# The second layer's first two batches prepared inside the experts' stage

## What was changed

The experts' tiles come in 16 runs instead of 8: first up to eight tiles of each expert, then the rest of each. All rows of batches 0 and 1 lie in the first eight tiles of their expert. The table is made with one tile to a partition (two columns for 136 tiles), turned by TensorE and copied into one row; each token's final row in `rows_out` is now worked out in the experts' stage, in four pieces. Four of the eight fills at the ends of the experts' rows go to ScalarE's queue, and the scatters of batch 14 are issued from an earlier slot.

In the experts' stage, from pair 36 on, the engines gather, add and normalise the rows of batches 0 and 1, turn both, project queries, keys and values of batch 0, split and write the parts, and stack groups 0 and 1 (of four), one transfer to a pair of tiles on each of SyncE's and ScalarE's queues. Layer one starts at slot 0; it uses the two sets of stacks in the other order, because the first expert weights lie in the stack that batch 0 used.

```diff
-    FIRST_STACK = FIRST_TURN + len(turns) + 2
+    FIRST_STACK = FIRST_PART + PARTS4 * len(weights4)
+    GATHER, ROWS, FACTORS, NORMALISE = (38, 46), (36, 51), (45, 60), (42, 57)
+    XNT, KEYS, QUERIES, VALUES = (43, 58), 45, 47, 49
+    SPLIT, PARTS_OUT, STACK = (49, 47), (52, 50), (53, 52)
...
+        def stack_early(eng, j, which):
+            if j == STACK[which]:
+                eng.wait_ge(parts_out[which], 16)
+                eng.wait_ge(stack_set, 3)
+            if 0 <= j - STACK[which] < STACK_DMAS:
+                g, n = divmod(j - STACK[which], STACK_DMAS // 2)
+                stack_part(eng, (q_stack, k_stack)[which], scratch, g, which, n, stacked[g])
...
+            def gather(b, k):                        # GpSimd
+                if k == 0:
+                    pool.wait_ge(slot_step, SLOT_STEPS)
+                    if b == 0:
+                        for lane in range(LANES):
+                            pool.wait_ge(stored[lane], 16 * len(range(lane, FIRST_TILES * NE // PAIR, LANES)))
...
+                nc.gpsimd.indirect_dma_start(out=chosen_rows[:, k, :], out_offset=None, in_=dram["rows_out"][0:FIRST_TILES * NE].rearrange("j n e -> (j n) e"),
...
+                if early_turn(j) is not None:        # TensorE, in expert_rows(j)
+                    kind, b, half = early_turn(j)
+                    bank = y_bank[j % 2][:, BOTH:2 * BOTH]
+                    if kind == "xnT":
+                        pe.wait_ge(xn_ready, b + 1)
+                    elif half == 0:
+                        pe.wait_ge(y_ready, XNT[0] + 2)
+                    if kind in ("q", "k"):
+                        nc.tensor.matmul(bank, wqk[:, "qk".index(kind), :], xnT[:, half * S // 2:(half + 1) * S // 2], start=True, stop=True)
...
# VectorE, after the additions of pair j
+                    if 0 <= j - FIRST_SLOTS < 2 + 2 * CHUNKS_OF_SLOTS:
+                        final_slots(j - FIRST_SLOTS)
...
+                    for b in range(2):
+                        if 0 <= j - ROWS[b] < TT:
+                            first_rows(b, j - ROWS[b])
+                        if j == NORMALISE[b]:
+                            first_normalise(b)
+                    for which in range(2):
+                        if 0 <= j - SPLIT[which] < 2:
+                            first_split(which, j - SPLIT[which])
+                    if 0 <= j - (NJ - 3) < 2:
+                        clear_queries(j - (NJ - 3))
...
# layer zero: scatters of batch NB - 2
+    POOL_WORK += [("scatter", k, F + 39 + max(0, k - 2), {NB - 2}) for k in range(2 * 2 * TT)]
...
# layer zero: the table
-            after(nc.vector.tensor_tensor(passed[:, :, :], tile_no[:, :].unsqueeze(2).broadcast_to([P, NJ, NE]),
-                                          wide(ends[:, :], NJ), ALU.is_ge))
+            after(nc.vector.tensor_tensor(passed[:, :, :], tile_no[:, :].unsqueeze(2).broadcast_to([P, TC, RUNS]),
+                                          wide(ends[:, :], TC), ALU.is_ge))
...
-            after(nc.vector.tensor_copy(m["slots"][:, :], slots_f[:, :]))
...
# layer one
-    SP_WORK += [("first_queries", g, (-4, -2, 1, 7)[g]) for g in range(G)]
+    SP_WORK += [("first_queries", g, 3 * (g - 2)) for g in range(2, G)]
...
-    FIRST, LAST = -30, QUADS * (NB - 1) + F + 41
+    FIRST, LAST = 0, QUADS * (NB - 1) + F + 41
```

More of the change, by code:

```diff
@@ L90, in stack_parts, with stack_part @@
                 copy(0, PARTS - 1, 0, 1)
+def stack_part(eng, stack, scratch, g, which, n, stacked):
+    half, i = divmod(n, PARTS) if n < 2 * PARTS else (1, PARTS)
+    slots = g * HG + 2 * half
+    blocks = 1 if i == PARTS else PARTS if half == 0 or i < PARTS - 1 else PARTS - 1
+    row = 0 if i == PARTS else HALF * half + SLAB * i
+    part = PARTS - 1 if i == PARTS else i if which == 0 else 0
+    step = 0 if which == 0 else 1
+    eng.dma_start(stack[row:row + blocks * D, slots:slots + 2, :].rearrange("p h t -> p (h t)"),
+                  bass.AP(scratch.tensor, (which * PARTS + part) * P * S + slots * S, [[step * P * S, blocks], [H * S, D], [1, 2 * S]])
+                  ).then_inc(stacked, 16)
 def stack_max(sp, stack, rowmaxT, g, max_rows):
@@ L208 @@
 PAIR = 2
+FIRST_TILES = 8
+RUNS = 2 * NE
 LANES = 4
@@ L307, in layer_zero @@
                   ("first_bias", 0, 1),
-                  ("factors2", 0, F + 24)] + [("scatter", k, F + 40 + k) for k in range(2 * 2 * TT)]
+                  ("factors2", 0, F + 24)] + [("scatter", k, F + 40 + k, set(range(NB)) - {NB - 2}) for k in range(2 * 2 * TT)]
+    POOL_WORK += [("scatter", k, F + 39 + max(0, k - 2), {NB - 2}) for k in range(2 * 2 * TT)]
     SP_WORK = [("max_out", g, 4 * g + 7) for g in range(G)] + [("parts", 0, -11), ("parts", 1, -9)]
@@ L488, in _ @@
             sp.wait_ge(table, len(WIDTH) + 3)
[L489 to L492, removed]
+            for e in range(NE // 2):
+                fill_end(sp, e)
             sp.wait_ge(filled, 16 * (NE + spare_tiles(NB)))
@@ L848, in _ @@
                         counted(b)
+            pe.wait_ge(table, TABLE_MADE)
+            pe.wait_ge(oT_ready, NB * G)
+            for k in range(2 * TC):
+                last = nc.tensor.transpose(pv_bank[0:1, k * P:(k + 1) * P], tile_of[:, k:k + 1], ident[:, :])
+            last.then_inc(tiles_turned, 1)
         @block.scalar
@@ L960, in _ @@
                         ratios(b)
+            act.wait_ge(table, len(WIDTH) + 3)
+            for e in range(NE // 2, NE):
+                fill_end(act, e)
         @block.vector
@@ L1190, in _ @@
             after(nc.vector.tensor_scalar(tiles[:, :], tiles[:, :], 1.5 * 2.0 ** 23, 1.5 * 2.0 ** 23, ALU.add, ALU.subtract))
-            after(nc.vector.tensor_tensor(by_expert[:, :, :], upto[:, :, :], wide(tiles[:, :], NE), ALU.mult))
-            after(nc.vector.tensor_reduce(ends[:, :], by_expert[:, :, :], X_AXIS, ALU.add))
-            after(nc.vector.tensor_tensor(passed[:, :, :], tile_no[:, :].unsqueeze(2).broadcast_to([P, NJ, NE]),
-                                          wide(ends[:, :], NJ), ALU.is_ge))
+            after(nc.vector.tensor_scalar(lengths[:, 0:NE], tiles[:, :], float(FIRST_TILES), None, ALU.min))
@@ new lines, in _ @@
+            after(nc.vector.tensor_tensor(lengths[:, NE:RUNS], tiles[:, :], lengths[:, 0:NE], ALU.subtract))
+            after(nc.vector.tensor_tensor(by_run[:, :, :], upto[:, :, :], wide(lengths[:, :], RUNS), ALU.mult))
+            after(nc.vector.tensor_reduce(ends[:, :], by_run[:, :, :], X_AXIS, ALU.add))
+            after(nc.vector.tensor_tensor(starts[:, :], ends[:, :], lengths[:, :], ALU.subtract))
+            after(nc.vector.tensor_tensor(passed[:, :, :], tile_no[:, :].unsqueeze(2).broadcast_to([P, TC, RUNS]),
+                                          wide(ends[:, :], TC), ALU.is_ge))
@@ L1195, in _ @@
             after(nc.vector.tensor_reduce(expert_f[:, :], passed[:, :, :], X_AXIS, ALU.add))
-            after(nc.vector.tensor_tensor(passed[:, :, :], passed[:, :, :], wide(tiles[:, :], NJ), ALU.mult))
+            later = passed[:, :, NE - 1]
+            after(nc.vector.scalar_tensor_tensor(row_f[:, :], later, float(FIRST_TILES), tile_no[:, :], ALU.mult, ALU.add))
+            after(nc.vector.scalar_tensor_tensor(expert_f[:, :], later, -float(NE), expert_f[:, :], ALU.mult, ALU.add))
+            after(nc.vector.tensor_tensor(passed[:, :, :], passed[:, :, :], wide(lengths[:, :], TC), ALU.mult))
@@ L1202, in _ @@
[L1202 to L1209, removed]
@@ L1236, in experts @@
         w4 = sb("fp4_w", [P, len(weights4), HID])
+        free = w4[:, :, :].rearrange("p k n -> p (k n)")
+        qk_f = [free[:, 0:S], sb("k_f", [P, S])]
+        qk_parts = [free[:, S + which * PARTS * S // 2:S + (which + 1) * PARTS * S // 2].bitcast(BF16).rearrange("p (a n) -> p a n", a=PARTS)
+                    for which in range(2)]
         fp4_tmp = {"scales": sb("fp4_scales", [P, 4, HID // BLOCK]), "quotient": sb("fp4_quotient", [P, HID]),
@@ L1245, in experts @@
         fp4_scaled, fp4_sized, fp4_rounded = sem("fp4_scaled"), sem("fp4_sized"), sem("fp4_rounded")
+        slot_step, queries_cleared = sem("slot_step"), sem("queries_cleared")
+        gathered, row_step, added = [sem(f"gathered{i}") for i in range(TT)], sem("row_step"), sem("added")
+        stats_done, ln_step, xn_ready, slot_copied, combined = (
+            m[n] for n in ("stats_done", "ln_step", "xn_ready", "slot_copied", "combined"))
+        split_step, parts_out, stacked = m["split_step"], m["parts_out"], m["stacked"]
         stack_set, w1_copied = sem("stack_set"), sem("w1_copied")
@@ L1256, in turn_of, with early_turn, parts_of @@
             return j - FIRST_TURN if 0 <= j - FIRST_TURN < len(turns) else None
+        def early_turn(j):
+            for b in range(2):
+                if j - XNT[b] in range(2):
+                    return "xnT", b, j - XNT[b]
+            for kind, at0 in (("k", KEYS), ("q", QUERIES), ("v", VALUES)):
+                if j - at0 in range(2):
```

(154 more changed lines are left out.)

192 lines of the change are left out of this document (81 added, 111 removed).

## What the kernel has to compute

```python
x = x + L0_attn(layernorm(x))   # causal, 16 heads of 8, with biases and an output projection
x = x + L0_ffn(layernorm(x))    # 8 experts, top 2
x = x + L1_attn(layernorm(x))   # 16 heads, no mask
x = x + L1_ffn(layernorm(x))    # gated, 352 wide, operands rounded blockwise to FP4

# L0_ffn
gate_probs = softmax(x @ Wg + bg)
topk_probs, topk_idx = top_k(gate_probs, 2)
weights = one_hot(topk_idx) . (topk_probs / sum(topk_probs))
h = gelu(einsum('bsd,edf->bsef', x, W1) + b1)
y = einsum('bsef,efd->bsed', h, W2) + b2
out = einsum('bsed,bse->bsd', y, weights)
# L1_attn
q, k, v = (heads(x @ w) for w in (w_Q, w_K, w_V))
out = softmax(q @ k.T / sqrt(8)) @ v
```

## Baseline

| | before |
|---|---|
| median of 3 runs | 2241.28 us |
| profiled execution, its own time | 2242.28 us |
| profiled execution, span | 2240.6 us |
| TensorE (PE) busy | 1976.3 us, 88% |
| VectorE (DVE) busy | 1621.2 us, 72% |
| ScalarE (ACT) busy | 1429.5 us, 64% |
| GpSimd (POOL) busy | 1135.3 us, 51% |

### One profiled run, no edit

How to read it: one execution, slowest core, us unless ns; L and a number is a source line. 1 busy time by engine, 2 the same in 40 slices (tenths; PEclk the granted TensorE clock), 3 DMA queues, 4 the chain that set the end, 5 groups by cost and what they waited for, 6 DMA issues and landing times.

```text
span 2240.6 us, 48473 instructions
## 1 busy us (share of the span) xinstructions
PE 1976.3 (88%) x14043; PEld 998.4 (45%) x14043; DVE 1621.2 (72%) x4318; ACT 1429.5 (64%) x3359; POOL 1135.3 (51%) x1891
## 2 busy tenths in 40 slices
PE   4999999999999939999738989999988999998995
PEld 1555555455555429999712223333333333333333
DVE  7887888887888743332256788888888888878855
ACT  1666766666666625555416777777777777777774
POOL 7334745637464263333255566566665666654221
PEclk7999999999999969999958999999999999999998
DMA  3342322223232112222222221222222112211100
GB/s 91 92 133 74 97 81 86 87 75 96 78 97 76 45 68 77 72 68 69 59 72 74 68 67 55 65 62 62 61 65 65 59 61 63 65 57 55 56 6 14
DMA packets 144101, 155.35 MB, mean 69 GB/s; under 512 B 32160, under 2 KB 111712, under 8 KB 143584
## 3 DMA queue, kind: packets, MB, share of 16 engines
q1 hardware_dynamic: 132064, 131.71, 19.4%
q0 software_dynamic: 8192, 16.79, 2.7%
q10 hardware_dynamic: 3584, 3.75, 0.6%
HBM read 102.87 MB, written 47.71 MB: 67 GB/s over the span
## 4 chain that ended last, share of the span: by engine, by line
PE 25%; DVE 16%; issue 4%; ACT 2%; POOL 2%; DMA 1%; ACTq 0%; SPq 0%; DVEq 0%; POOLq 0%
DVE l_rowmax L2142 9%; PE bank L1834 6%; PE bank L1822 6%; PE pair L1811 3%; PE bank L1908 2%; PE bank L1881 2%; PE pair L1888 2%; PE bank L1848 1%; DVE l_hq L154 1%; DVE l_stats L2234 1%; DVE l_hq L177 1%; PE pair L1867 1%; PE bank L1898 1%; ACT l_probs L2009 1%; ACT l_xn L2083 1%
## 5 line engine op out<-in xcount | busy, mean ns | idle before, releaser
L2142 DVE TENSOR_REDUCE l_rowmax<-pair 128x2 f32<-128x1024 f32 x512 | 597.3, 1217 | 142.7 <-PE pair L1811 142.7
L2009 ACT ACTIVATE l_probs<-bank 128x512 f32<-128x512 f32 x1024 | 554.2, 601 | 86.1 <-PE bank L1822 79.0
L980 DVE CUSTOM_DVE_ANT_0 pair<-pair,mask_rows_q 128x512 f32<-128x512 f32 (+3 forms) x1024 | 476.6, 519 | 81.7 <-PE pair L698 75.6
L862 ACT ACTIVATE l_probs<-bank 128x256 f32<-128x256 f32 (+3 forms) x769 | 307.5, 443 | 109.0 <-PE bank L712 105.3
L1822 PE MATMUL bank<-q_stack,k_stack 128*128 128x512 bf16 x1024 | 321.1, 389 | 18.5 <-ACT l_probs L2009 12.7
L698 PE MATMUL pair<-k_stack,q_stack 96*128 96x512 bf16 (+3 forms) x1024 | 315.0, 312 | 23.7 <-DVE l_rowmax L980 15.5
L1834 PE MATMUL bank<-l_probs,v_aug 128*32 128x512 f32 x2048 | 277.8, 614 | 2.5 <-ACT l_oT L2066 2.4
L1811 PE MATMUL pair<-k_stack,q_stack 64*128 64x512 bf16 x1024 | 177.5, 393 | 91.0 <-DVE l_rowmax L2142 70.2
L710 PE MATMUL bank<-q_stack,k_stack 128*128 128x256 bf16 (+3 forms) x769 | 232.5, 307 | 0.2
L724 PE MATMUL bank<-l_probs,v_aug 128*32 128x512 f32 (+3 forms) x2048 | 192.3, 448 | 20.2 <-ACT l_probs L862 17.5
L1822 PEld LDWEIGHTS bank<-q_stack,k_stack 128*128 128x128 bf16 x1024 | 75.1, 97 | 246.7 <-ACT l_probs L2009 137.4
(11 more groups left out here) (328 smaller groups left out, 3437.6 us busy)
## 6 DMA issues: line engine op xcount, KB each, us to landing
q_stack<-scratch SPq DMA_DIRECT2D x192, 96.0 KB
k_stack<-scratch SPq DMA_DIRECT2D x180, 96.0 KB
q_stack<-scratch SPq DMA_DIRECT2D x320, 48.0 KB
k_stack<-scratch SPq DMA_DIRECT2D x300, 48.0 KB
scratch<-l_q_parts SPq DMA_DIRECT2D x32, 384.0 KB, 2.6
scratch<-l_k_parts SPq DMA_DIRECT2D x30, 384.0 KB, 2.6
experts_rows<-rows_in SPq DMA_DIRECT2D x136, 64.0 KB, 1.8
rows_out<-experts_y SPq DMA_DIRECT2D x68, 128.0 KB, 1.8
```

Of the source, the lines that this page charges most:

```text
L862: nc.scalar.activation(probs[:, (a * HG + j) % PSLOTS, c0:S], bank[:, c0:S], ACT.Exp, scale=SCALE).then_inc(t_read, 1)
L980: nc.vector.tensor_tensor_reduce(scores, scores, m["mask_rows_q"][:, S - keys(t):S], 1.0, LOWEST, ALU.add, ALU.max, rowmax[:, g % 2, c:c + ...
L2009: nc.scalar.activation(probs[:, (a * HG + j) % PSLOTS, :], bank[:, :], ACT.Exp, scale=SCALE).then_inc(t_read, 1)
L2142: nc.vector.tensor_reduce(largest, banks[:, :].rearrange("p (k n) -> p k n", k=2), X_AXIS, ALU.max).then_inc(s_read, 1)
```

## A guess before measuring

TensorE is never idle for long in the experts' stage, then has next to nothing to do while batch 0 is prepared. Sum: -38.9 - 2.5 - 1.5 + 4.6 + 1 = -37.3 us, so 2204 us, range 2195 to 2214.

## Timing with the edit

Run time went down by 1.6%.

The kernel takes 2205.34 us, the median of 4 runs (2203.53 to 2205.64); the kernel before, timed beside it, 2238.70 us (2234.65 to 2245.76). The ratio of the two kernels' runs is 0.984, 95% interval 0.9821 to 0.9858. Of 2238.70 us that is 36 us less, between 32 and 40; the two medians alone lie 33.4 us apart. The forecast was 2204 us, 2195 to 2214.

A forecast was written before the change was run, and what follows sets the result against it.

The forecast's parts named there:

- the forecast term: Between experts' stage and second layer: scores start about when GpSimd's first copy starts now, 1149.6 - 1110.7 = 38.9 us saved.
- The price in the experts' stage: On TensorE's full stretch: early transposes, projections and values for two batches cost 4.6 us, and perhaps 1 us of waits.
- The head: End of layer zero: routing table loses its long operations and one batch's scatters start earlier, 2.5 us saved.
- Layer one's first slots: Second layer's first slots lose batch 1's statistics and normalising, 1.5 us saved.
- The way to the other side: Experts' stage: VectorE's and GpSimd's waits stall some twenty pairs over 2 us each, giving 2245 us; chance of slower 0.02.

## Looking back

### Why the prediction was right

**Main cause.** The preparation of the second layer's batch 0 stood alone between two stages: 41.3 us passed from the experts' last addition to the first score. With the change 2.4 us pass. That is -38.9 us, the forecast term to a tenth. The term came so close because it set the new start of the scores where GpSimd's first copy started: both wait for the same thing, the end of the experts' stage, 2.4 us after the last addition in either kernel. With the early work undone and the table, tile order and scatters of the change kept, the stretch was 41.2 us and the time that of before (2241.73 against 2242.26 us, ratio 1.000). With only the stacking put back behind the experts, the first score came 8.45 us later and waited for the stacked queries, at 2209.68 us. So it is the emptied stretch that pays, and what is left in it shows up in the start of the scores. How much of such a late start reaches the end is less sure: of 7.7 us (8.45 less the 0.7 by which the experts' stage became shorter) the medians show 4.3. The mean granted clock, 0.953 before and 0.961 after, is no second cause: taking 42 us at 0.55, the first line below, out of the 2240.6 us at 0.953 leaves a mean of 0.961.

Busy times before (stretch, total, then PE, PEld, DVE, ACT and POOL busy in us with instruction counts, granted clock, DMA share, GB/s):

```profile
1108.00:1150.00 42.00, 5.28 (x10) 2.02 (x12) 13.95 (x31) 1.78 (x3) 22.25 (x29) 0.55 0.22 61
1150.00:1174.00 24.00, 15.92 (x58) 5.35 (x55) 22.45 (x27) 3.68 (x6) 15.97 (x24) 0.64 0.26 77
```

and after:

```profile
1111.00:1114.00 3.00, 0.61 (x4) 0.14 (x4) 0.30 (x1) 0.00 (x0) 0.00 (x0) 1.00 0.15 44
1114.00:1137.00 23.00, 14.77 (x44) 3.13 (x45) 21.79 (x20) 2.71 (x4) 8.47 (x14) 0.55 0.23 64
```

In the first stretch of before the busiest engine, GpSimd, works 22.25 of 42 us: it is a chain of steps that wait for each other. The second stretch of each, the ten slots of maxima alone, has VectorE busy for 22.45 of 24 and 21.79 of 23 us. TensorE comes out of the experts at a granted clock of 1.00, and its first four matmuls take 0.61 us where before they took 1.03; but VectorE sets the pace from there on, and TensorE's granted clock has a mean of 0.55 in the next 23 us.

**The price in the experts' stage.** The forecast was 4.6 us for the early TensorE work and 1 us of waits. Against the kernel with the early work undone the stage grew from 267.0 to 273.8 us, 6.8. By the pairs' steps, batch 0 (pairs 43 to 51) costs 4.1 us and batch 1's transposes 1.5 (pairs 57 to 60), 5.6 in all. One more piece is at pair 63 (0.75 us), a wait for a tile's rows beside the stacking transfers: it was gone when these were put back. The rest, 0.5 us, is at the last pair (2.48 us, against 1.95 with the early work undone). There VectorE clears rows of the query stack for 1.76 us, and the last addition starts only as that ends, at 1110.46 us, though TensorE's last matmul ended at 1109.64:

```profile
1108.77 1.76 DVE L1626 MEMSET q_stack<- 64x2048 uint32 x1 [0.37 <-issue]
```

That the 5.6 us equal the 4.6 + 1 of the forecast is luck. Pair 43, with its wait for the normalised rows, takes 5.31 us; the pair that turns the same rows takes 4.23 when the turning and all behind it come one pair later. Pair 58 takes 5.14, where a pair with two transposes and no wait takes 4.01. So the waits cost some 2.2 us, twice the forecast, and the work some 3.4 instead of 4.6. The transfers and the clearing, 1.3 us, were left out.

**The head.** The forecast was 2.5 us, for the shorter table and the earlier scatters of one batch. The stretch went from 35.0 to 32.6 us in the trace, but through the scatters: in both kernels the experts' first transpose comes 8.2 us after GpSimd's last scatter, and before, the table was done 2 us before GpSimd's part ended. Before, GpSimd started the last batch's eight scatters 1.6 us after VectorE had their slots (820.23 to 821.82), behind the scatters of batch 14, and took 11.1 us for them; after, it started 0.28 us after (818.53 to 818.81) and took 10.0. These two make 2.4 us. The shorter table has at most a small share: it ended 29.1 us after batch 15's last addition, and GpSimd's part now ends 28.6 us after it, so the old table would have kept some 0.5 us, an estimate; no run has the one without the other. And without the early work the head brought no time that the runs could tell from nothing (interval -2.7 to +2.5 us), so its gain is seen in the traces and not shown in the times.

**Layer one's first slots.** The forecast was 1.5 us. The first exponential came 24.6 us after the first score before, 23.8 after; in the kernel with the early work undone 25.4. That is 0.9 to 1.7 us, in one execution each. The whole of layer one is 2.5 to 4.5 us shorter than in those two, of which 2 us lie within what two executions of the same code differ by. So this term is not shown either.

**The sum.** From the profiles: -38.9 in the stretch, +6.7 in the experts, -2.4 in the head, -2.5 in layer one, -1.7 of spread in layer zero: -38.8, the difference of the spans (2240.6 to 2201.8). The runs say -36, and the forecast was -37.3.

**The way to the other side** (stalls of over 2 us in each of some twenty pairs) did not come: no pair after 42 took over 5.31 us, 1.5 above the undisturbed step.

### What to carry to other kernels

Where a stage begins with a chain of small dependent steps, none of which fills an engine, its length is the prize for starting it inside the stage before; price it as the time from the last result of one stage to the first main instruction of the next, and subtract what lands on the engine that is full there. Place the steps so that the full engine never reaches one before its operand is there, and count the transfers too: beside those moved in here, the full engine waited 0.75 us in one pair for its rows. At a boundary, look which engine leaves last before a term is given to one that is merely slow: here that was GpSimd and not VectorE with its table. Test a part on its own before you credit it, and compare stretches between fixed points of the trace rather than spans, since one execution's spread can be as large as a small term.

### What the runs showed of the hardware

A short wait on TensorE cost more than its own length. In the kernel with the change, at pair 43:

```profile
1011.14 1.30 DVE L1594 TENSOR_SCALAR experts_xn<-x_res,experts_rstd 128x128 f32<-128x128 f32 x4
...
1012.59 0.41 PE L1461 MATMUL bank<-ident,experts_xn 128*128 128x128 f32 x2
1013.39 2.29 PE L1469 MATMUL bank<-w,experts_hT 128*128 x16 [0.38 <-ACT experts_hT L1496]
```

VectorE ends the normalised rows at 1012.44 us, TensorE's hidden matmuls of the next pair end at 1012.59, and the transposes start at once. Yet 0.38 us of idle time follow, and the next 16 matmuls take 2.29 us instead of 1.95; the pair takes 5.31 us, where one with the same transposes and rows long ready takes 4.01. With the rows ready one pair earlier the gap was gone (4.23 us). Behind the wait stand two loads of the expert's number into a register, one ahead of each eight matmuls. TensorE's records of them (count, shortest, median and longest in ns, first and last start), in this pair and in the one that turns the same rows with everything one pair later, where the transposes start at 1018.28 us:

```profile
L1300 PEldq TENSOR_LOAD <-tile_expert x2: 298/298/299, 1012.6 to 1013.8; - x2
...
L1300 PEldq TENSOR_LOAD <-tile_expert x2: 298/302/306, 1016.5 to 1017.7; - x2
```

Without a pending wait both loads are done before the transposes start. With it the first starts only once the transposes have, and the second once the first matmuls have, which fits both pieces; no run took the loads out.

Two memsets on VectorE in one pair stretch a stage that TensorE fills. The upper halves of the stacks are cleared in pairs 24 to 26 after the change:

```profile
939.17 1.76 DVE L1632 MEMSET k_stack<- 64x2048 uint32 x1 [0.37 <-issue]
...
941.42 1.76 DVE L1635 MEMSET k_stack<- 3x2048 f32 x1 [0.48 <-DVE k_stack L1632]
...
943.68 2.05 PE L1436 MATMUL bank<-experts_rowsT,experts_w 128*128 128x128 f32 x16 [1.50 <-DVE experts_rowsT L1642]
```

Three rows take VectorE as long as 64, and TensorE waits 1.5 us for the rows that VectorE copies afterwards. Pairs 25 and 26 take 5.21 us each and pair 27 4.14; before, the same 3.2 us stood at pairs 40 to 42, so the change neither pays nor saves them.

GpSimd's DRAIN at the end of layer zero, behind the scatters, took 2.68 or 2.69 us in all five kernels, and in the traces no engine starts on the next stage until it is over.
